# A macaron block with expert-choice feed-forward: rows fetched and added by indirect DMAs instead of one-hot products

## The chip, the cores and the metric

The kernel runs on one core of one Trainium2 chip. The metric is the device time of one execution in microseconds. Of the engines named here PE (TensorE) multiplies matrices, DVE (VectorE) and ACT (ScalarE) work on elements and read PSUM, POOL (GpSimd) works on elements in SBUF, and SP (SyncE) issues DMAs. Each engine runs its own list of instructions in order and waits on semaphores.

## The reference

The input `x` is 16 sequences of 256 tokens with 128 channels, float32. Three residual steps follow each other: half a feed-forward, a linear recurrence, and half a feed-forward with the same weights.

```python
def _L0_ffn_ref(x, gate_w, w1, w2):          # 8 experts
    cap = int(EXPERT_CAPACITY * T / E)       # 64 tokens per expert and sequence
    probs = jax.nn.softmax(jnp.einsum('BTC,CE->BTE', x, gate_w), axis=-1)
    top_p, top_idx = jax.lax.top_k(jnp.transpose(probs, (0, 2, 1)), cap)
    xin = jnp.take_along_axis(x[:, None, :, :], top_idx[..., None], axis=2)
    h = jax.nn.gelu(jnp.einsum('BElC,ECH->BElH', xin, w1), approximate=False)
    y = jnp.einsum('BElH,EHC->BElC', h, w2) * top_p[..., None]
    return jnp.zeros((B, T, C), x.dtype).at[b_idx, top_idx].add(y)

x = x + 0.5 * _L0_ffn_ref(_layernorm(x), gate_w, w1, w2)
x = x + _L0_attn_ref(_layernorm(x), W_in, b_in, log_A, B_vec, C, D)   # u = zW + b; scan over t; hC + zD
x = x + 0.5 * _L0_ffn_ref(_layernorm(x), gate_w, w1, w2)
```

Each expert picks its 64 best tokens of each sequence; a token can be picked by several experts or by none. The hidden width is 512.

## The kernel before

The 16 sequences are four groups of four. Each group goes through the feed-forward twice, so there are eight phases (0 to 3 the first pass, 4 to 7 the second). A unit is one expert in one phase: 256 slots (four sequences of 64 tokens), 64 units in all. Units 0 to 31 are the first pass.

Products of the experts are made in fp16 halves: a float32 number is split into a high half and the rest (the low half), and a product is three fp16 products, high by high and the two crossed ones. `up(n, j)` is the first product of unit n (two halves j, six matmuls each), `gelu` reads it from PSUM on ACT, `high` (ACT, for some units DVE) makes the high half of the hidden values, `h_parts` (DVE) the low half, and `down(n, j)` is the second product, again 12 matmuls a unit. `y_copy`, `turn_y` and `y_weigh` bring a pair of units back to rows of tokens and weigh them with the router's probability.

Tokens are moved by one-hot matrices. For each sequence DVE builds them from the chosen indices (`build`), PE turns them (`turn_onehot`), ACT copies them (`turned_copy`), PE multiplies them with the normalised rows (`gather`), and ACT and DVE copy the result (`xin_copy`, `low_copy`). On the way back the weighed rows are split (`y_high_copy` on ACT, `y_low` on POOL), PE multiplies them with the one-hots (`scatter`), ACT scales the sum (`o_copy`), and POOL adds it to `x` in SBUF (`x_update`). `x` stays in SBUF throughout.

Routing is done for two phases at a time, four times in all: `scores`, `softmax_diff`, `softmax_exp`, `softmax_probs`, `turn_probs`, `rows_copy`, eight rounds (`a_round`, eight maxima, their places, and their removal), `topk_double`, `turn_topk`, `topk_spread`. The layer norms are `ffn_stats`, `ffn_rstd` (POOL), `ffn_norm`, `xn_low` (POOL) and, for the recurrence, `att_stats`, `rstd_of_att` (POOL), `att_norm`; the recurrence itself is `att_turn`, `att_in_proj`, `att_scan`, `att_out_proj`, `att_add`, with `att_skip` on POOL for the product with D.

The order of all these calls is written out for each engine as a list, and the lists differ: on PE, for instance, `down` stands some two units behind `up`. A step that is late holds whatever stands behind it in its engine's list.

Of the kernel before, what the change touches and what calls it, by code (L numbers as in the profile page):

```python
# [8 lines left out]
INT32 = mybir.dt.int32  # L9
# [24 lines left out]
def macaron_kernel(nc, x_d, w_in_d, b_in_d, log_a_d, b_vec_d, c_d, d_d, gate_d, w1_d, w2_d, out_d):  # L34
# [4 lines left out]

    B, T, C = x_d.shape  # L40
# [11 lines left out]
    SLOTS = GB * CAP  # L52
    UNITS = NPH * E
    ROUNDS = CAP // 8
    BUFS = 4
    assert C == P and SLOTS == 256 and 2 * CAP == P and HC == 4 and NG == 4 and TH == 2 and E == 8
# [5 lines left out]
    Y_SCALE = 2.0 ** -15  # L62
# [5 lines left out]
    DVE_HIGH = {0: (1, 4, 7), 2: (2, 6), 4: (2, 6), 6: (1, 3, 5, 7), 7: (1, 3, 5, 7)}  # L68
    DVE_LOW_COPY = (0, 3, 5, 7)

    def on_dve(n):
        return n % E in DVE_HIGH.get(n // E, ())

    def act_highs(n):

        return sum(not on_dve(m) for m in range(n + 1))

    def low_copies(p):

        return GB * sum(k < p for k in DVE_LOW_COPY)  # L80

    ctx = ExitStack()
    with ctx:
# [9 lines left out]
        hf = w1f[:, :, :].rearrange("p e h -> p (e h)").rearrange("p (u s) -> p u s", u=BUFS)  # L93
# [6 lines left out]
        d_row = sb("d_row", [P, C])  # L100
        b_in = sb("b_in", [P, 1])
# [8 lines left out]
        iota = sb("iota", [P, T], FP16)  # L110
        half_neg = sb("half_neg", [P, CT])
        amax = sb("amax", [P, 2 * PAIRS + 1])
# [18 lines left out]
        xn = sb("xn", [P, NG, 2, GT, C], FP16)  # L131
        xt = sb("xt", [P, 2, CT, 2, P], FP16)
        za = sb("za", [P, CT, C])
        zd = sb("zd", [P, CT, C])
        zt = sb("zt", [P, CT * P])
# [16 lines left out]
        idx_s = sb("idx_s", [P, NG, PAIRS, GB])  # L152
        top_s = sb("top_s", [P, NG, PAIRS, GB])

        xo = sb("xo", [P, GB, TH, C])
        onehot = sb("onehot", [P, 3, GB, PAIRS, T], FP16)
        onehot_t = sb("onehot_t", [P, 2, TH, PAIRS * P], FP16)
        xin = sb("xin", [P, 2, 2, E, GB, CAP], FP16)
        hs = sb("hs", [P, BUFS, 2, HC * SLOTS], FP16)
        yt = sb("yt", [P, GB, 2, CAP])  # L160
        yf = sb("yf", [P, 2, GB, C])
        ys = sb("ys", [P, 2, GB, PAIRS, C], FP16)

        ps = ctx.enter_context(nc.psum_tensor("ps", [P, 8, 512], FP32))
        ATT, Y, TURN, GA, GB_BANK = 3, 4, 5, 6, 7
        att_ps, turn_ps, y_ps = ps[:, ATT, :], ps[:, TURN, :], ps[:, Y, :]
        FINAL_BANKS = [GA, GB_BANK, ATT, 0]
        gate_sum, w_sums = ps[:, 0, 0:1], (ps[:, 1, 0:1], ps[:, 2, 0:1])
# [6 lines left out]
        gate_in, w2_in, att_in = sem("gate_in"), sem("w2_in"), sem("att_in")  # L175
        w1_in = [sem(f"w1_in{k}") for k in range(2)]
        consts = sem("consts")
# [3 lines left out]
        w1_high, w2_scaled, w2_high = sem("w1_high"), sem("w2_scaled"), sem("w2_high")  # L181
        w1_split, w2_split = sem("w1_split"), sem("w2_split")
        gate_high, gate_split = sem("gate_high"), sem("gate_split")
        loga_exp = sem("loga_exp")
        dve_chain, act_chain, pool_chain = sem("dve_chain"), sem("act_chain"), sem("pool_chain")
        ln_var, ln_rstd, xn_high, xn_ready = sem("ln_var"), sem("ln_rstd"), sem("xn_high"), sem("xn_ready")
# [3 lines left out]
        topk_doubled, topk_turned, topk_read = sem("topk_doubled"), sem("topk_turned"), sem("topk_read")  # L190
        onehot_ready, turned, turned_copied = sem("onehot_ready"), sem("turned"), sem("turned_copied")
        gathered, high_copied, low_copied = sem("gathered"), sem("high_copied"), sem("low_copied")
        up_done, gelu_done, h_high, h_low = sem("up_done"), sem("gelu_done"), sem("h_high"), sem("h_low")
        down_done, y_copied = sem("down_done"), sem("y_copied")
        y_turned, y_weighed, y_high, y_split = sem("y_turned"), sem("y_weighed"), sem("y_high"), sem("y_split")
        scattered, o_copied, x_updated = sem("scattered"), sem("o_copied"), sem("x_updated")
        y_final, x_final = sem("y_final"), sem("x_final")
        att_var, att_rstd, z_ready, xd_added = sem("att_var"), sem("att_rstd"), sem("z_ready"), sem("xd_added")
        zt_ready, zt_copied, u_ready, bt_ready = sem("zt_ready"), sem("zt_copied"), sem("u_ready"), sem("bt_ready")
        hseq_ready, v_ready, v_added = sem("hseq_ready"), sem("v_ready"), sem("v_added")  # L200
        out_sent = sem("out_sent")

        def tiles_of(c):

            lo = (c % (2 * NG)) * CT
            return slice(lo, lo + CT)

# [6 lines left out]
        def _(sp):  # L214
            xv = x_d.rearrange("b (h p) c -> p (b h) c", p=P)
            ov = out_d.rearrange("b (h p) c -> p (b h) c", p=P)
            w1v = w1_d.rearrange("e c h -> c e h")
            sp.dma_start(gwf[:, :], gate_d).then_inc(gate_in, 16)
# [13 lines left out]
            for g in range(NG - 1):  # L232
                sp.wait_ge(x_updated, (NG + g + 1) * GB)
                sp.dma_start(ov[:, g * GT:(g + 1) * GT, :], x[:, g * GT:(g + 1) * GT, :]).then_inc(out_sent, 16)
            for j in range(2):
                sp.wait_ge(x_final, 2 * j + 2)
                lo = (NG - 1) * GT + j * CT
                sp.dma_start(ov[:, lo:lo + CT, :], x[:, lo:lo + CT, :]).then_inc(out_sent, 16)
            sp.wait_ge(out_sent, (NG + 1) * 16)

        @block.gpsimd
        def _(pool):
# [7 lines left out]
            nc.gpsimd.iota(iota[:, :], pattern=[[1, T]], base=0, channel_multiplier=0,  # L250
                           allow_small_or_imprecise_dtypes=True).then_inc(consts, 1)
# [16 lines left out]
            def att_skip(a):  # L268
                pool.wait_ge(z_ready, a + 1)
                if a > 0:  # L270
                    pool.wait_ge(xd_added, a)
                chain.link(nc.gpsimd.tensor_tensor(zd[:, :, :], za[:, :, :],
                                                   d_row[:, :].unsqueeze(1).broadcast_to([P, CT, C]), ALU.mult))
                xs = x[:, tiles_of(a), :]
                nc.gpsimd.tensor_tensor(xs, xs, zd[:, :, :], ALU.add).then_inc(xd_added, 1)

            def y_low(yp):
                pool.wait_ge(y_high, yp + 1)
                hi, lo = (ys[:, part, :, yp % PAIRS, :] for part in range(2))
                nc.gpsimd.tensor_tensor(lo, yf[:, yp % 2, :, :], hi, ALU.subtract).then_inc(y_split, 1)  # L280

            def x_update(sb_):
                p, b = divmod(sb_, GB)
                pool.wait_ge(o_copied, sb_ + 1)
                lo = (p % NG) * GT + b * TH
                nc.gpsimd.tensor_tensor(x[:, lo:lo + TH, :], x[:, lo:lo + TH, :], xo[:, b, :, :], ALU.add).then_inc(x_updated, 1)  # L286

            def w2_low(i):
                pool.wait_ge(w2_high, i + 1)
                for e in (2 * i, 2 * i + 1):  # L290
                    nc.gpsimd.tensor_tensor(w2s[:, 1, e, :, :], w2f[:, e, :, :], w2s[:, 0, e, :, :], ALU.subtract).then_inc(w2_split, 1)
# [114 lines left out]
        def _(act):  # L406
# [1884 lines left out]
```

## Time and profile before

| | us |
|---|---|
| median of 3 runs | 406.81 (406.51 to 408.02) |
| the profiled execution | 409.87 |
| its span, first to last instruction | 408.1 |
| PE, DVE, ACT, POOL busy | 320.6, 319.4, 296.2, 163.2 |

The busy times are sums over the whole span. Stages with different limits follow each other, so the table by stretches further down says more than these totals. PE's records overlap since matmuls are pipelined.

### The profile page before, as it was taken

To read this page: it belongs to the slowest core of one execution; us is meant where nothing else is said; L and a number is where in the kernel's file an instruction comes from. 1 tells how busy PE (TensorE), PEld (TensorE's weight loads), DVE (VectorE), ACT (ScalarE), POOL (GpSimd) and SP (SyncE) were. 2 spreads that over 40 slices of the span, in tenths; PEclk is the share of its full clock that TensorE was granted. 3 is DMA by queue.
4 is the path that set the end of the run, shared out by engine and by line. 5 is a ranking of instruction groups with operands and counts; after the bars stand their busy time and mean duration, and the time that the engine had idled before them with its cause. 6 is when DMAs were issued, how large, how long until landed. Compare 5 with 4: busy or idle time off the path is not lost.

```text
span 408.1 us, 8032 instructions
## 1 busy us (share of the span) xinstructions
PE 320.6 (79%) x3022; PEld 259.3 (64%) x3022; DVE 319.4 (78%) x865; ACT 296.2 (73%) x412; POOL 163.2 (40%) x141
## 2 busy tenths in 40 slices
PE   0420685789599789999968698998987687999995
PEld 0420443568487567779857565787876474888974
DVE  5779459956989999998688899989978890688553
ACT  1559469499886779878975269896997339988741
POOL 4508007620628535874223575442533530013151
PEclk9999999699899999999989779999999969999999
DMA  7930000000000000000000000000000101000011
GB/s 237 312 88 0 0 2 3 0 2 2 0 2 0 2 2 2 0 2 2 2 2 2 0 2 1 2 2 2 0 2 2 51 2 51 2 2 2 2 51 53
DMA packets 11494, 9.10 MB, mean 22 GB/s; under 512 B 832, under 2 KB 9408, under 8 KB 11456
## 3 DMA queue, kind: packets, MB, share of 16 engines
q1 hardware_dynamic: 11456, 8.59, 7.2%
q8 instruction: 24, 0.39, 0.4%
q14 instruction: 14, 0.11, 0.1%
HBM read 6.49 MB, written 2.10 MB: 21 GB/s over the span
## 4 chain that ended last, share of the span: by engine, by line
PE 38%; DVE 35%; ACT 13%; issue 7%; POOL 4%; DMA 1%; DVEq 0%; SPq 0%; ACTq 0%
PE ps L1668 12%; PE ps L1652 8%; PE ps L1686 7%; DVE onehot L1129 5%; DVE hs L1151 4%; PE ps L1634 4%; DVE zf L993 4%; DVE hseq L1042 3%; ACT w1f L463 3%; ACT hs L471 3%; DVE stats L982 2%; PE ps L1677 2%; DVE idx L1092 2%; PE ps L1623 2%; DVE za L993 2%
## 5 line engine op out<-in xcount | busy, mean ns | idle before, releaser
L1652 PE MATMUL ps<-xin,w1s 128*128 128x256 f16 x768 | 104.0, 275 | 6.9 <-ACT w1f L463 4.6
L1668 PE MATMUL ps<-hs,w2s 128*128 128x256 f16 x768 | 103.5, 278 | 7.0 <-DVE hs L1151 4.0
L1151 DVE SCALAR_TENSOR_TENSOR hs<-w1f,h_scale,hs 128x1024 f16<-128x1024 f32 x64 | 86.3, 1349 | 27.8 <-ACT hs L471 23.9
L463 ACT ACTIVATE w1f<-ps,gelu_scale 128x512 f32<-128x512 f32 x128 | 86.5, 694 | 9.1 <-PE ps L1652 8.4
L280 POOL TENSOR_TENSOR ys<-yf,ys 128x512 f16<-128x512 f32 x31 | 45.4, 1464 | 109.1 <-ACT ys L483 109.1
L1652 PEld LDWEIGHTS ps<-xin,w1s 128*128 128x128 f16 x768 | 73.4, 98 | 22.3 <-ACT w1f L463 7.3
L1668 PEld LDWEIGHTS ps<-hs,w2s 128*128 128x128 f16 x768 | 75.2, 100 | 19.2 <-DVE hs L1151 4.9
L471 ACT ACTIVATE hs<-w1f,h_scale 128x1024 f16<-128x1024 f32 x49 | 56.7, 1157 | 2.1 <-PE ps L1668 1.5
L1686 PE MATMUL ps<-ys,onehot 128*128 128x128 f16 x512 | 39.4, 240 | 8.1 <-ACT xo L490 6.1
L1686 PEld LDWEIGHTS ps<-ys,onehot 128*128 128x128 f16 x512 | 34.8, 109 | 12.2 <-ACT xo L490 9.8
L1634 PE MATMUL ps<-onehot_t,xn 128*128 128x512 f16 x128 | 35.5, 402 | 6.4 <-DVE xin L1137 2.6
L1129 DVE TENSOR_SCALAR onehot<-iota,idx_s 128x256 f16<-128x256 f16 x128 | 40.4, 383 | 0.1
L286 POOL TENSOR_TENSOR x<-x,xo 128x256 f32<-128x256 f32 x28 | 25.7, 919 | 34.7 <-ACT xo L490 34.5
L445 ACT COPY onehot_t<-ps 128x1024 f16<-128x1024 f16 x32 | 32.7, 1021 | 8.5 <-PE ps L1623 8.2
L256 POOL TENSOR_TENSOR rstd<-var_eps,half_neg 128x4 f32<-128x4 f32 x16 | 19.6, 1225 | 45.9 <-DVE var_eps L989 45.9
L1159 DVE TENSOR_TENSOR yf<-ps,top_s 128x512 f32<-128x512 f32 x32 | 22.0, 687 | 13.8 <-PE ps L1677 8.5
L490 ACT ACTIVATE xo<-ps,out_scale 128x256 f32<-128x256 f32 x28 | 13.3, 473 | 24.6 <-PE ps L1686 24.4
L483 ACT CAST ys<-yf 128x512 f16<-128x512 f32 x32 | 19.9, 621 | 14.0 <-DVE yf L1159 12.6
L262 POOL TENSOR_TENSOR xn<-zf,xn 128x512 f16<-128x512 f32 x16 | 20.5, 1279 | 21.6 <-DVE xn L1016 21.6
L1623 PE MATMUL ps<-ident,onehot 128*128 128x128 f16 x256 | 22.1, 236 | 6.7 <-DVE onehot L1129 3.3
L1623 PEld LDWEIGHTS ps<-ident,onehot 128*128 128x128 f16 x256 | 18.1, 107 | 13.8 <-DVE onehot L1129 7.5
L477 ACT COPY yt<-ps 128x512 f32<-128x512 f32 x32 | 18.7, 585 | 10.6 <-PE ps L1668 8.1
(111 smaller groups left out, 466.7 us busy)
## 6 DMA issues: line engine op xcount, KB each, us to landing
w1f<-in_L_ffn_w_dram SPq DMA_DIRECT2D x2, 1024.0 KB, 9.7
x<-in_L_attn_x_dram SPq DMA_DIRECT2D x3, 512.0 KB, 7.2
out_dram<-x SPq DMA_DIRECT2D x3, 512.0 KB, 3.2
x<-in_L_attn_x_dram SPq DMA_DIRECT2D x2, 256.0 KB, 3.4
out_dram<-x SPq DMA_DIRECT2D x2, 256.0 KB, 2.4
w_in<-in_L_attn_W_in_dram SPq DMA_DIRECT2D x1, 64.0 KB, 4.1
c_mat<-in_L_attn_C_dram SPq DMA_DIRECT2D x1, 64.0 KB, 3.0
d_row<-in_L_attn_D_dram SPq DMA_DIRECT2D x1, 64.0 KB, 3.4
```

Of the source, the lines that this page charges most:

```text
L280: nc.gpsimd.tensor_tensor(lo, yf[:, yp % 2, :, :], hi, ALU.subtract).then_inc(y_split, 1)
L286: nc.gpsimd.tensor_tensor(x[:, lo:lo + TH, :], x[:, lo:lo + TH, :], xo[:, b, :, :], ALU.add).then_inc(x_updated, 1)
L445: nc.scalar.copy(onehot_t[:, sb_ % 2, :, :].rearrange("p h s -> p (h s)"), ps[:, bank, :].bitcast(FP16)).then_inc(turned_copied, 1)
L463: nc.scalar.activation(hf[:, n % BUFS, j * 512:(j + 1) * 512], ps[:, (2 * n + j) % 3, :], ACT.Gelu, scale=gelu_scale[:, :]).then_inc(gelu_ ...
L471: nc.scalar.activation(hs[:, n % BUFS, 0, :], hf[:, n % BUFS, :], ACT.Copy, scale=h_scale[:, :]).then_inc(h_high, 1)
L1129: last = nc.vector.tensor_scalar(onehot[:, p % 3, b, q, :], iota[:, :], idx_s[:, p % NG, q, b:b + 1], None, ALU.is_equal)
L1151: nc.vector.scalar_tensor_tensor(hs[:, u, 1, :], hf[:, u, :], h_scale[:, :], hs[:, u, 0, :], ALU.mult, ALU.subtract).then_inc(h_low, 1)
L1623: last = nc.tensor.transpose(dst[:, h, q, :], onehot[:, p % 3, b, q, h * P:(h + 1) * P], ident16[:, :])
L1634: last = nc.tensor.matmul(ps[:, bank + part, :], xn[:, p % NG, part, b * TH + h, :], onehot_t[:, sb_ % 2, h, :], start=(h == 0), stop=(h = ...
L1652: last = nc.tensor.matmul(ps[:, (2 * n + j) % 3, m * SLOTS:(m + 1) * SLOTS], w1s[:, a, e, k4 * P:(k4 + 1) * P], xin[:, p % 2, b, e, :, :]. ...
L1668: last = nc.tensor.matmul(dst, w2s[:, a, e, k4, :], hs[:, n % BUFS, b, k4 * SLOTS:(k4 + 1) * SLOTS], start=(k4 == 0 and k == 0), stop=(k4 ...
L1686: last = nc.tensor.matmul(ps[:, bank, h * C:(h + 1) * C], onehot[:, p % 3, b, q, h * P:(h + 1) * P], ys[:, part, b, q, :], start=(h == 0 a ...
```

## The change

Tokens are no longer moved by one-hot products. SP writes the normalised rows (both halves of a row side by side) to a DRAM tensor per phase (`rows_write`). For each unit POOL issues two indirect DMAs (`fetch`) that read the 128 chosen rows each into SBUF; PE turns them (`turn_in`, one unit at a time for the first two, then two together) and ACT copies them (`xin_copy`). On the way back POOL issues two indirect DMAs per unit (`add_rows`) that add the weighed float32 rows to a tensor in DRAM: `mid` in the first pass, the output in the second. `mid` starts as a copy of the input. An add waits until the same half of the unit before has landed. SP reads `x` back from `mid` (`x_read`) for the recurrence and writes it to the output (`x_write`) after it.

In the phases 0 to 3 the units 0 to 3 of each phase (`WIDE`) take the second product in float32 from `hf` and `w2f`, without halves: four matmuls, no `high`, no `h_parts`. GELU is one instruction of 1024 elements instead of two of 512. The high half of the weights and of the first eight normalised tiles is made on ACT in one pass, the low half of the weights on DVE instead of POOL. The product with D goes to PE (`d_mat`), so `att_skip` goes. The lists of all engines are written anew; in the new DVE list the rounds of the third routing stand behind `h_parts(31)`.

```diff
+    RING = 8
+    TURNS = [(n,) for n in range(SINGLES)] + [(n, n + 1) for n in range(SINGLES, UNITS, 2)]
+    WIDE = {0: (0, 1), 1: (0, 1), 2: (0, 1), 3: (0, 1)}
...
+            def rows_write(c):
+                q, j = c // 2, c % 2
+                sp.wait_ge(xn_ready, c + 1)
+                sp.dma_start(rows_v[q][:, j * CT:(j + 1) * CT, :],
+                             xn[:, q % 2, j * CT:(j + 1) * CT, :, :].rearrange("p t s c -> p t (s c)")).then_inc(rows_out[q], 16)
+
+            def x_read(a):
+                sp.wait_ge(added[a % 2], 16 * E * (a // 2 + 1))
+                sp.dma_start(x[:, tiles_of(a), :], mv_d[:, tiles_of(a), :]).then_inc(x_back[a], 16)
...
+            def fetch(n):
+
+                p, e = divmod(n, E)
+                pool.wait_ge(placed, phases_placed(p))
+                pool.wait_ge(rows_out[p], 2 * 16)
+                if n >= RING:
+                    pool.wait_ge(in_turned, TURN_OF[n - RING] + 1)
+                for h in range(HALVES):
+                    nc.gpsimd.indirect_dma_start(out=fetched[:, n % RING, h, :], out_offset=None, in_=rows_d[p],
+                                                 in_offset=bass.IndirectOffsetOnAxis(ap=places[:, p % NG, h, e:e + 1], axis=0)
+                                                 ).then_inc(tokens_in[n % RING], 16)
+
+            def add_rows(n, h):
+
+                p, e = divmod(n, E)
+                pool.wait_ge(y_weighed, n // 2 + 1)
+                pool.wait_ge(homed, phases_placed(p))
+                if n > 0:
+                    pool.wait_ge(added[h], 16 * n)
+                else:
+                    pool.wait_ge(mid_in, 16)
+                if p >= NG and e == 0:
+                    pool.wait_ge(x_out[2 * (p % NG) + h], 16)
+                nc.gpsimd.indirect_dma_start(out=sums_d[p // NG],
+                                             out_offset=bass.IndirectOffsetOnAxis(ap=homes[:, p % NG, h, e:e + 1], axis=0),
+                                             in_=yf[:, n // 2 % 3, h, n % 2, :], in_offset=None, compute_op=ALU.add
+                                             ).then_inc(added[h], 16)
...
             def att_stats(a):
-                dve.wait_ge(x_updated, 2 * a + 2)
+                dve.wait_ge(x_back[a], 16)
...
             def y_weigh(yp):
                 p, i = divmod(yp, PAIRS)
                 dve.wait_ge(y_turned, yp + 1)
-                if yp >= 2:
-                    dve.wait_ge(y_split, yp - 1)
+                dve.wait_ge(placed, phases_placed(p))
+                if yp >= 3:
+                    for h in range(HALVES):
+                        dve.wait_ge(added[h], 16 * (2 * (yp - 3) + 2))
...
             def turn_in(k):
+
+                for n in TURNS[k]:
+                    hold(tokens_in[n % RING], 2 * 16 * (n // RING + 1))
+                hold(xt_copied, min(4, asked["xt"]))
+                hold(in_copied, asked["in"])
...
             def down(n, j):
+                    if wide(n):
+                        last = nc.tensor.matmul(dst, w2f[:, e, k4, :], hf[:, n % BUFS, slots], start=(k4 == 0), stop=(k4 == HC - 1))
```

## Rows read from the trace of the kernel before

**Rows 1.** The page: busy us and instructions by engine; the last chain by engine.

```profile
PE 320.6 (79%) x3022; PEld 259.3 (64%) x3022; DVE 319.4 (78%) x865; ACT 296.2 (73%) x412; POOL 163.2 (40%) x141
...
PE 38%; DVE 35%; ACT 13%; issue 7%; POOL 4%; DMA 1%; DVEq 0%; SPq 0%; ACTq 0%
```

**Rows 2.** First `up` (by line: ns, first and last start); end of first routing.

```profile
L1652 PE MATMUL ps<-xin,w1s x768: 269/273/421, 57.7 to 387.0; 128*128 128x256 f16 x192
...
40.53 0.17 DVE L1120 COPY idx_s<-ps 64x16 f32<-64x16 f32 x1
```

**Rows 3.** Stretches: length, busy of PE, PEld, DVE, ACT, POOL; clock, DMA share, GB/s.

```profile
57.70:225.70 168.00, 143.54 (x1380) 116.51 (x1381) 145.17 (x383) 135.73 (x186) 79.28 (x62) 0.96 0.01 1
...
251.00:399.00 148.00, 132.46 (x1267) 109.80 (x1267) 110.45 (x232) 113.41 (x162) 48.56 (x39) 0.98 0.04 12
399.00:408.10 9.10, 4.49 (x71) 4.05 (x68) 3.04 (x6) 1.20 (x2) 0.91 (x1) 0.92 0.21 59
```

**Rows 4.** Groups by line: busy us, mean ns, idle before; one-hot builds, `y_low`.

```profile
L280 POOL TENSOR_TENSOR ys<-yf,ys 128x512 f16<-128x512 f32 x31 | 45.4, 1464 | 109.1 <-ACT ys L483 109.1
...
L1129 DVE TENSOR_SCALAR onehot<-iota,idx_s 128x256 f16<-128x256 f16 x128 | 40.4, 383 | 0.1
```

**Rows 5.** PE busy in both passes, pairwise for lines L1623, L1634, L1686.

```profile
57.70:225.70 168.00, 7.32 (x96) 0.96 0.01 1
251.00:399.00 148.00, 6.55 (x80) 0.98 0.04 12
...
57.70:225.70 168.00, 12.34 (x48) 0.96 0.01 1
251.00:399.00 148.00, 12.37 (x48) 0.98 0.04 12
...
57.70:225.70 168.00, 13.60 (x192) 0.96 0.01 1
251.00:399.00 148.00, 15.05 (x192) 0.98 0.04 12
```

**Rows 6.** Prices: eight transposes, a float32 matmul, then `down` and `h_parts` by line.

```profile
346.71 0.61 PE L1623 MATMUL ps<-ident,onehot 128*128 128x128 f16 x8
...
148.11 0.91 PE ps L1726 x2
...
L1668 PE MATMUL ps<-hs,w2s 128*128 128x256 f16 x768 | 103.5, 278 | 7.0 <-DVE hs L1151 4.0
L1151 DVE SCALAR_TENSOR_TENSOR hs<-w1f,h_scale,hs 128x1024 f16<-128x1024 f32 x64 | 86.3, 1349 | 27.8 <-ACT hs L471 23.9
```

**Rows 7.** POOL: one power alone, then powers and `xn_low` by line.

```profile
5.60 1.02 POOL L256 TENSOR_TENSOR rstd<-var_eps,half_neg 128x4 f32<-128x4 f32 x1 [3.29 <-DVE var_eps L989]
...
L256 POOL TENSOR_TENSOR rstd<-var_eps,half_neg 128x4 f32<-128x4 f32 x16 | 19.6, 1225 | 45.9 <-DVE var_eps L989 45.9
L262 POOL TENSOR_TENSOR xn<-zf,xn 128x512 f16<-128x512 f32 x16 | 20.5, 1279 | 21.6 <-DVE xn L1016 21.6
```

**Rows 8.** DMAs of 64 KB: one issue on SP; KB each, us to landing.

```profile
22.02 0.43 SPq L229 DMA_DIRECT2D d_row<-in_L_attn_D_dram  x1
...
w_in<-in_L_attn_W_in_dram SPq DMA_DIRECT2D x1, 64.0 KB, 4.1
c_mat<-in_L_attn_C_dram SPq DMA_DIRECT2D x1, 64.0 KB, 3.0
```

**Rows 9.** Start and end of the third routing on DVE: start us, us.

```profile
202.15 0.29 DVE L1071 TENSOR_REDUCE ssum<-sexp 128x16 f32<-128x128 f32 x1 [0.43 <-ACT sexp L438]
...
231.44 0.17 DVE L1120 COPY idx_s<-ps 64x16 f32<-64x16 f32 x1
```

**Rows 10.** Normalising on DVE without and with POOL beside it, 13 to 16 us.

```profile
13.67 1.12 DVE L993 TENSOR_SCALAR zf<-x,mv,rstd 128x128 f32<-128x128 f32 x4
...
15.33 1.24 DVE L993 TENSOR_SCALAR zf<-x,mv,rstd 128x128 f32<-128x128 f32 x1
15.33 1.16 POOL L262 TENSOR_TENSOR xn<-zf,xn 128x512 f16<-128x512 f32 x1 [0.44 <-DVE xn L1016]
```

More of the change, by code:

```diff
@@ new lines, in _ @@
+            fetch(15)
+            add_rows(8, 0)
+            add_rows(8, 1)
+            fetch(16)
+            add_rows(9, 0)
+            add_rows(9, 1)
+            fetch(17)
+            add_rows(10, 0)
+            add_rows(10, 1)
+            fetch(18)
+            add_rows(11, 0)
+            add_rows(11, 1)
+            fetch(19)
+            add_rows(12, 0)
+            add_rows(12, 1)
+            fetch(20)
+            add_rows(13, 0)
+            add_rows(13, 1)
+            fetch(21)
@@ new lines, in _ @@
+            fetch(25)
+            add_rows(18, 0)
+            add_rows(18, 1)
+            rstd_of_att(3)
+            fetch(26)
+            add_rows(19, 0)
+            add_rows(19, 1)
+            fetch(27)
+            ffn_rstd(8)
+            fetch(28)
+            ffn_rstd(9)
+            add_rows(20, 0)
+            add_rows(20, 1)
+            fetch(29)
+            add_rows(21, 0)
+            add_rows(21, 1)
+            ffn_rstd(10)
+            fetch(30)
+            add_rows(22, 0)
@@ new lines, in _ @@
+            fetch(49)
+            add_rows(42, 0)
+            add_rows(42, 1)
+            fetch(50)
+            add_rows(43, 0)
+            add_rows(43, 1)
+            fetch(51)
+            add_rows(44, 0)
+            add_rows(44, 1)
+            fetch(52)
+            add_rows(45, 0)
+            add_rows(45, 1)
+            fetch(53)
+            add_rows(46, 0)
+            add_rows(46, 1)
+            fetch(54)
+            add_rows(47, 0)
+            add_rows(47, 1)
+            fetch(55)
@@ new lines, in _ @@
+            h_parts(22)
+            ffn_stats(9)
+            y_weigh(10)
+            att_add(2)
+            h_parts(23)
+            ffn_norm(8)
+            xn_high_part(8)
+            ffn_stats(10)
+            att_scan(3)
+            ffn_norm(9)
+            xn_high_part(9)
+            y_weigh(11)
+            att_add(3)
+            ffn_stats(11)
+            y_weigh(12)
+            h_parts(28)
+            ffn_norm(10)
+            xn_high_part(10)
+            h_parts(29)
+            att_stats(4)
@@ L1627, in gather @@
[L1627 to L1637 removed]
+                asked["topk"] += len(ROUTED[r])
@@ new lines, in _ @@
+            up(23, 0)
+            up(23, 1)
+            att_turn(2)
+            att_in_proj(2)
+            turn_in(13)
+            att_out_proj(1)
+            up(24, 0)
+            down(21, 0)
+            up(24, 1)
+            down(21, 1)
+            up(25, 0)
+            att_out_proj(2)
+            turn_y(10)
+            down(22, 0)
+            turn_in(14)
+            down(22, 1)
+            att_turn(3)
+            up(25, 1)
+            up(26, 0)
+            att_in_proj(3)
+            down(23, 0)
```

2110 lines of the change are left out of this document (914 added, 1196 removed).

## The prediction

> **What bounds the kernel now.** I read the page's totals and chain first, then the table by stretches, then single rows. No engine is full: PE is busy 79% of the span, DVE 78%, ACT 73%, and the chain that ended last is split between PE (38%) and DVE (35%) [rows 1]. So the limit moves from stage to stage. The table by stretches cuts the span at four points: the first matmul of `up` at 57.7 us [rows 2]; the last `down` of the first feed-forward pass (units 0 to 31) at 225.7; the first `up` of the second pass at 251.0; its last `down` at 399.0. PE is busy 143.5 of 168.0 us (85.4%) in the first pass and 132.5 of 148.0 (89.5%) in the second, DVE 145.2 and 110.5, and POOL only 79.3 and 48.6 [rows 3]. What the change empties is PE, DVE and ACT; what it fills is POOL, the engine with the most room. The forecast is a race between those two.
>
> **Edits whose cost is plain.** Gone are 128 one-hot builds on DVE (40.4 us), 31 subtractions on POOL (45.4) [rows 4], ACT's copies between these steps, and on PE the turning of one-hots, the gathers and the scatters: 7.3 + 12.3 + 13.6 = 33.2 us in the first pass, 6.6 + 12.4 + 15.1 = 34.0 in the second [rows 5]. PE gets back `turn_in`, four 128x128 fp16 transposes a unit; eight took 0.61 us, so 0.3 a unit, 9.8 us a pass [rows 6].
>
> Float32 for 16 units: `down` was 12 matmuls at 103.5/768 = 0.135 us, 1.62 a unit [rows 6]. It becomes 4 matmuls of 256 float32 columns. The trace has one of 512 columns, two records in 0.91 us, so 0.46 for 256 and 1.82 a unit: 0.2 dearer, 3.2 us over 16 units, all in the first pass [rows 6]. In return each such unit drops a pass of ACT and one of 1.35 us on DVE [rows 6]. The skip through D becomes 16 more float32 matmuls of 128 columns per pass, 0.23 each by the same row: 3.6 us.
>
> PE's load is then 143.5 - 33.2 + 9.8 + 3.2 + 3.6 = 126.9 us in the first pass and 132.5 - 34.0 + 9.8 = 108.3 in the second. DVE's in the first pass falls to about 145 - 48 x 0.38 (builds) - 16 x 1.35 + 8 x 1.35 (weight splits, taken over from POOL) = 116; neither DVE nor ACT bounds a stage. I cost at nothing: GELU in one piece of 1024, single weight passes, and SP's new transfers (rows to DRAM, x read back, x written out), since the DMA engines are busy 0.01 of the first pass and 0.04 of the second [rows 3]. If that cover fails, SP's list is in order, so a late `x_read` holds the `rows_write` behind it. On DVE `y_weigh` now waits for the adds of three pairs back and `att_stats` for `x_back`, with `h_parts` queued behind both; three pairs are some 25 us of POOL's work, so I cost these at nothing as well.
>
> **POOL.** The changed kernel issues 256 indirect DMAs from POOL: two `fetch` and two `add_rows` per unit. The trace of before has no DMA issued from POOL. Nearest rows: a POOL instruction on 4 elements a partition takes 1.02 us alone and 1.22 on average; on 512 elements 1.46 [rows 4, 7]. From below, SP spends 0.43 us on issuing a 64 KB DMA [rows 8], but on a queue of the hardware kind. I take **t = 1.05 us**, near the row with least data in it, and keep 0.43 and 1.46. A page bears on it, and nothing here depends on it: the Trainium skill, "DMA: Bandwidth & Descriptors", section "Specifications", gives about 1 us to the first byte of a DMA prepared by GpSimd; as an estimate of t that would give the sum below to within 7 us.
>
> Landing of 64 KB: 3.0 us for `c_mat`, 4.1 for `w_in`, both beside other loads [rows 8]. I take 3.0, since later the engines are nearly idle. The waits are in POOL's order: `add_rows(n, h)` waits until the same half of unit n-1 has landed, and behind it stand the next fetches and `ffn_rstd`/`xn_low`, for which the layer norm waits. A half is reissued after four issues, 4.2 us, against t + 3.0 = 4.05: just hidden.
>
> **The sum, stage by stage.**
> - Start. The index list is on the partitions at 40.7 in before [rows 2]. One `w1_low` and the second weight scale come ahead of it and two slow copies are no longer slowed: 42. Two issues (2.1), landing (3.0), four transposes (0.3) and a half-size copy (0.6) put the first `up` at **48** instead of 57.7.
> - First pass. PE 126.9 us at before's share of 85.4% is 148.5: last `down` at 196.5 (before 225.7). POOL: 128 x 1.05 = 134, 14 small powers x 1.22 = 17 and 8 `xn_low` x 1.28 = 10 [rows 7]: 42 + 161 = 203. Near one another; PE decides, since the last fetch stands some 25 us ahead of POOL's end.
> - Between. The second pass needs its own routing. In before it ran from 202.15 to 231.6, 29.5 us [rows 9]; after has the same eight rounds, and puts them behind `h_parts(31)` instead of among units 27 to 31. From about 193 that is 222.5. Then four issues (4.2), 3.0, turning (0.6) and a copy (1.0): `up(32)` at 231, against 251.0. PE waits here some 25 us, as DVE's rounds are next to be late.
> - Second pass. PE: 108.3 at 89.5% is 121, last `down` at 352, plus a tail like before's 9.1 [rows 3]: 361. POOL: 222.5 + 128 x 1.05 + 8.8 (three powers, four `xn_low`) + 3.0 landing = **368.7**. POOL is the later one.
>
> So the span is 234.3 + 128 t while t is under 1.12 (PE sets the first pass), and about 109 + 240 t above (POOL sets both). The profiled execution of before had a span of 408.1 and a time of 409.9, and the median is 406.8. 368.7 + 1.8 - 3.1 = 367; POOL will not be without a gap, so I say **370**. A measurement of this kernel can tell some 0.5%, 2 us, from no change.
>
> **Rivals.**
> 1. *POOL's issue is dear* (the slower side). Above t = 1.245 the second formula passes 408; at 1.46, the price of POOL's 512-element operation, the span is 460. For it: POOL's small instructions average 1.22, an indirect DMA has 128 addresses to read and to write, and an accumulating one does more. Against: the undisturbed 1.02. Chance 0.18; around 1.25 to 1.29 it ends between 408 and 419.
> 2. *POOL's issue is cheap*, t under 0.9: PE decides, 345 to 362. For it: SP's 0.43. Chance 0.17.
> 3. *DVE and POOL lock one another out.* In the prologue four normalising instructions took 1.12 us; a little later a single one took 1.24, beside an `xn_low` of 1.16 that began with it [rows 10]. If the preparation of a DMA behaves like that POOL operation, each of the 20 normalise groups after the start (1.12 each) and each of 8 casts (0.43) stops POOL for its length: 26 us, a span of 395, 385 to 400. The Trainium skill, "SBUF — State Buffer", section "SBUF: two separate sides", says just this of DMAs prepared on GpSimd: a DVE operation that uses both ports keeps it from writing descriptors. By that rule the trace's lock carries over; no row of before shows a descriptor written. Chance 0.13.
> 4. *The chain of adds.* If an accumulating write lands in 4.1 us, as `w_in` did, a half comes round every 5.15 us instead of 4.2, 30 us more in the second pass and some in the first: 385 to 420. Chance 0.08.
>
> **How the numbers follow.** The forecast (358 to 384) has 0.44, the rest is with the rivals in the order above: 0.18, 0.17, 0.13, 0.08. The range runs from 345, the low end of rival 2, to 418, which takes in rivals 3 and 4 and the near part of rival 1; about 0.17 lies outside. Slower by over 0.5%: rival 1 and half of rival 4, 0.22. Within 0.5%: 0.04. Faster: 0.74.
>
> **What would show it.** In the changed profile: POOL's DMA issues 1.0 to 1.1 us apart when nothing is waited for; the first `up` at 48; the last `down` of unit 31 near 196 and `up(32)` near 231, with `ranked` and `top` on DVE ahead of it in the chain; in the second pass PE waiting for fetched rows, and POOL never idle for long. Rival 1 shows as issues 1.25 us apart or more, rival 3 as issues that are long only beside `zf` and `za`, rival 4 as POOL waiting for `added`, rival 2 as POOL waiting for `y_weighed` or `in_turned`. What would make it wrong most: t, which enters 256 times, and the 29.5 us of routing, which could grow where DVE now stands behind `x_back`.

## The result, and the profile after

| | before | after |
|---|---|---|
| median, us | 407.34 (406.51 to 408.02, 4 runs) | 528.19 (527.78 to 530.90, 4 runs) |
| span of the profiled execution, us | 408.1 | 525.9 |
| mean granted clock of TensorE in it | 0.961 | 0.839 |

The ratio is 1.298 (95% interval 1.293 to 1.303): the changed kernel is 30% slower. The forecast was 370 with a range from 345 to 418.

The page of after, busy time by engine and the chain that ended last, beside [rows 1]:

```profile
PE 309.5 (59%) x2370; PEld 248.5 (47%) x2370; DVE 238.4 (45%) x698; ACT 232.0 (44%) x256; POOL 400.5 (76%) x306
...
POOL 54%; issue 30%; DMA 8%; SPq 4%; PE 1%; POOLq 1%; DVE 0%; DVEq 0%
POOL fetched L341 18%; POOL out_dram L356 16%; POOL mid L356 15%; DMA mid<-yf,homes 4%; SPq L267 3%; POOL xn L327 2%; POOL rstd L321 2%; DMA rows<-xn 2%; DMA out_dram<-yf,homes 1%; POOL rstd_a L331 1%; DMA x<-mid 1%; DMA fetched<-rows,places 0%; PE ps L1593 0%; SPq L268 0%; PE ps L1615 0%
```

The change did what it says: PE, DVE and ACT each lost work. POOL went from 163 to 400 us busy, and the chain, which was split between PE and DVE, is now POOL's: 54% of the span POOL works, 30% is "issue", which the profile puts down where it sees nothing that an engine waits for. The idle part of it is smaller: POOL itself stands idle as "issue" for 75.7 us (14%) before its DMAs, and much of the rest lies beside DMAs that POOL's own rows show as running. POOL's indirect DMAs by line (busy us, mean ns of one, then the idle time before them and what ended it):

```profile
L341 POOL DMA_INDIRECT fetched<-rows,places x128 | 143.9, 1124 | 58.4 <-issue 35.4 <-DVE places L1146 22.1 <-DMA mid<-yf,homes 0.6
L356 POOL DMA_INDIRECT out_dram<-yf,homes x64 | 104.8, 1638 | 23.7 <-issue 21.5 <-DMA out_dram<-yf,homes 1.9 <-DVE homes L1149 0.3
L356 POOL DMA_INDIRECT mid<-yf,homes x64 | 104.8, 1637 | 21.3 <-issue 18.8 <-DMA mid<-yf,homes 2.6
```

Busy 143.9 + 104.8 + 104.8 = 353.5 us; "issue" 35.4 + 21.5 + 18.8 = 75.7 us. Together 429 us for 256 DMAs, **1.68 us each** where the prediction had 1.05. The 429 us are 90% of the 477 between the start of the first fetch (42.6) and the end of the last add (519.3). The difference to the prediction is 256 x 0.63 = 161 us of POOL's time, and the miss is 158. That the two agree so closely is chance, since the prediction's sum took the first pass from PE and not from POOL. A steady stretch of POOL shows how it is made up (start, duration, operation, idle before):

```profile
404.54 1.59 POOL L356 DMA_INDIRECT out_dram<-yf,homes  x1 [0.30 <-issue]
406.43 1.02 POOL L341 DMA_INDIRECT fetched<-rows,places  x1 [0.31 <-issue]
407.75 0.98 POOL L341 DMA_INDIRECT fetched<-rows,places  x1 [0.30 <-issue]
409.04 1.62 POOL L356 DMA_INDIRECT out_dram<-yf,homes  x1 [0.31 <-issue]
410.97 1.59 POOL L356 DMA_INDIRECT out_dram<-yf,homes  x1 [0.30 <-issue]
412.86 1.54 POOL L341 DMA_INDIRECT fetched<-rows,places  x1 [0.30 <-issue]
```

A unit is two fetches of 1.0 and two adds of 1.6 with 0.30 us of idle time before each: 406.43 to 412.86, 6.4 us, where the prediction had 4 x 1.05 = 4.2. The last row is a longer fetch, of which more below. PE stands waiting for the rows (waits of PE, then of POOL: us in total, times, longest):

```profile
PE ps L1575 <- DMA fetched<-rows,places: 103.9, 21, 7.7
...
POOL fetched L341 <- issue: 35.4, 124, 0.3
POOL fetched L341 <- DVE places L1146: 22.1, 1, 22.1
POOL out_dram L356 <- issue: 21.5, 62, 0.7
POOL mid L356 <- issue: 18.8, 60, 0.7
...
DVE stats_a L1001 <- DMA x<-mid: 10.7, 3, 5.8
```

POOL itself waits for little: 22.1 us once, for the first list of places at the start, 14 us in all ahead of its own small steps, and 1.9 + 2.6 us for earlier adds to land. The last row is DVE's wait for `x` read back; its 5.8 us lie between the passes. The stages, cut at the first `up`, the last `down` of unit 31, the first `up` of unit 32 and the last `down`, as in [rows 3]:

```profile
48.10:262.50 214.40, 151.62 (x1142) 122.48 (x1143) 100.50 (x287) 97.38 (x105) 181.64 (x137) 0.87 0.33 58
262.50:303.60 41.10, 19.42 (x87) 13.05 (x85) 28.86 (x117) 7.74 (x10) 28.47 (x24) 0.71 0.33 55
303.60:503.40 199.80, 128.68 (x1049) 105.27 (x1046) 73.94 (x138) 99.06 (x101) 163.37 (x117) 0.82 0.29 45
503.40:525.90 22.50, 1.04 (x6) 0.42 (x4) 0.69 (x1) 0.69 (x1) 12.42 (x8) 0.58 0.29 26
```

Columns: length; busy us of PE, PEld, DVE, ACT, POOL; clock, DMA share, GB/s. Every stage is longer than in before: 214 against 168, 41 against 25, 200 against 148, 22.5 against 9.1. In the passes PE is busy 71% and 64% of the time, POOL 85% and 82%, and POOL's "issue" fills most of the rest.

### The profile page after: what moved, and what is told of

The parts are those of the page before. It is cut to its first block, busy times and chain, and to the rows that moved or that the text cites. A ratio compares the mean times of both kernels' runs of the same rounds, so it can differ in the third digit from the quotient of the medians.

```text
span 525.9 us, 6774 instructions
## 1 busy us (share of the span) xinstructions
PE 309.5 (59%) x2370; PEld 248.5 (47%) x2370; DVE 238.4 (45%) x698; ACT 232.0 (44%) x256; POOL 400.5 (76%) x306
## 4 chain that ended last, share of the span: by engine, by line
POOL 54%; issue 30%; DMA 8%; SPq 4%; PE 1%; POOLq 1%; DVE 0%; DVEq 0%
POOL fetched L341 18%; POOL out_dram L356 16%; POOL mid L356 15%; DMA mid<-yf,homes 4%; SPq L267 3%; POOL xn L327 2%; POOL rstd L321 2%; DMA rows<-xn 2%; DMA out_dram<-yf,homes 1%; POOL rstd_a L331 1%; DMA x<-mid 1%; DMA fetched<-rows,places 0%; PE ps L1593 0%; SPq L268 0%; PE ps L1615 0%
## 5 line engine op out<-in xcount | busy, mean ns | idle before, releaser
L341 POOL DMA_INDIRECT fetched<-rows,places x128 | 143.9, 1124 | 58.4 <-issue 35.4
L356 POOL DMA_INDIRECT out_dram<-yf,homes x64 | 104.8, 1638 | 23.7 <-issue 21.5
L356 POOL DMA_INDIRECT mid<-yf,homes x64 | 104.8, 1637 | 21.3 <-issue 18.8
L651 ACT ACTIVATE hf<-ps,gelu_scale 128x1024 f32<-128x1024 f32 x64 | 71.2, 1112 | 63.4 <-PE ps L1593 63.1
L1169 DVE SCALAR_TENSOR_TENSOR hs<-hf,h_scale,hs 128x1024 f16<-128x1024 f32 x48 | 65.5, 1369 | 52.0 <-ACT hs L658 37.1
L1575 PE MATMUL ps<-ident,fetched 128*128 128x128 f16 x256 | 27.2, 270 | 103.9 <-DMA fetched<-rows,places 103.9
L640 ACT COPY xin<-ps 128x1024 f16<-128x1024 f16 (+1 forms) x33 | 32.5, 984 | 106.3 <-PE ps L1575 106.2
L1179 DVE TENSOR_TENSOR yf<-ps,weights 128x512 f32<-128x512 f32 x32 | 22.1, 690 | 111.8 <-PE ps L1625 86.0
L658 ACT ACTIVATE hs<-hf,h_scale 128x1024 f16<-128x1024 f32 x48 | 55.0, 1147 | 0.6
L1612 PE MATMUL ps<-hf,w2f 128*128 128x256 f32 x128 | 38.8, 434 | 1.3 <-ACT hf L651 1.3
L1612 PEld LDWEIGHTS ps<-hf,w2f 128*128 128x128 f32 x128 | 25.6, 221 | 4.8 <-ACT hf L651 1.7
```

What stands on the lines that cost most here:

```text
L341: nc.gpsimd.indirect_dma_start(out=fetched[:, n % RING, h, :], out_offset=None, in_=rows_d[p], in_offset=bass.IndirectOffsetOnAxis(ap=plac ...
L356: nc.gpsimd.indirect_dma_start(out=sums_d[p // NG], out_offset=bass.IndirectOffsetOnAxis(ap=homes[:, p % NG, h, e:e + 1], axis=0), in_=yf[ ...
L640: nc.scalar.copy(xin[:, lo:lo + len(units), :, :].rearrange("p u a s -> p (u a s)"), in_ps.bitcast(FP16)[:, 0:len(units) * 2 * SLOTS]).the ...
L651: nc.scalar.activation(hf[:, n % BUFS, :], ps[:, lo:lo + 2, :].rearrange("p a s -> p (a s)"), ACT.Gelu, scale=gelu_scale[:, :]).then_inc(g ...
L658: nc.scalar.activation(hs[:, n % BUFS, 0, :], hf[:, n % BUFS, :], ACT.Copy, scale=h_scale[:, :]).then_inc(h_high, 1)
L1169: nc.vector.scalar_tensor_tensor(hs[:, u, 1, :], hf[:, u, :], h_scale[:, :], hs[:, u, 0, :], ALU.mult, ALU.subtract).then_inc(h_low, 1)
```

## The experiments

Times are compared with 528.2 for after, spans and sums with its 525.9. The runs of before beside the experiments gave 407 to 411. The seven changed versions of after ran once each; its own four runs lie between 527.8 and 530.9. Six experiments change POOL's issues, two touch the float32 products, and the last three put fetches alone into the kernel before.

### Half of the adds

```diff
 def add_rows(n, h):
+    if h:
+        return
...
-added = [sem(f"added{k}") for k in range(HALVES)]
+added = [sem("added")] * HALVES
```

> The changed kernel without the adds of the second half of each unit (64 of the 128 adding DMAs; half of the weighed rows are never added). Theory, POOL's issue time binds: in the changed kernel an add takes 1.64 us of POOL and 0.30 us pass before the next, so 64 x 1.94 = 124 us go: 404 us, or up to 420 if PE or the routing binds before that. Rival, the chain of landings binds (an add waits for the landing of the one before in the same half): the half that stays has the same chain, so the time stays above 515 us.

Measured: 435.6 us, span 433.8, 92 less. The waits of POOL and its adds:

```profile
POOL out_dram L359 <- DMA out_dram<-yf,homes: 21.8, 9, 2.6
POOL mid L359 <- DMA mid<-yf,homes: 13.8, 6, 2.9
...
L359 POOL DMA_INDIRECT out_dram<-yf,homes x32 | 55.3, 1728 | 31.1 <-DMA out_dram<-yf,homes 21.8 <-issue 6.7 <-DVE homes L1152 2.6
L359 POOL DMA_INDIRECT mid<-yf,homes x32 | 54.4, 1699 | 22.4 <-DMA mid<-yf,homes 13.8 <-issue 8.3 <-DVE yf L1182 0.3
```

The adds' busy time fell by 99.9 us and the "issue" before them by 25.3, 125 together, as expected. But POOL now waits 35.6 us for earlier adds to land, where it waited 4.5. These 15 waits stand where adds follow one another without fetches between, nearly all at the ends of the two passes. With one half left, an add there is followed by the next add of the same half, and the landing is no longer hidden behind the other half's issue: the adds come 4.0 to 4.1 us apart (401.15, 405.18, 409.13). 125 - 31 = 94, against 92 measured. So the issues set the time of after, as the theory said; the rival's chain of landings binds only where no fetches are issued between, and costs 31 us of the gain here.

### Half of the fetches, and adds as plain writes

```diff
-for h in range(HALVES):
+for h in range(HALVES if n < RING else 1):
     nc.gpsimd.indirect_dma_start(out=fetched[:, n % RING, h, :], ...
```

> The changed kernel that fetches the second half of a unit only for the first eight units and then uses those old rows again (56 of the 128 fetches are left out, the adds stay). Theory, POOL's issue time binds: 56 x (1.12 + 0.30) = 80 us go: about 448 us. Rival, the adds and their landings bind alone: no change, 520 to 528 us.

```diff
-in_=yf[:, n // 2 % 3, h, n % 2, :], in_offset=None, compute_op=ALU.add
+in_=yf[:, n // 2 % 3, h, n % 2, :], in_offset=None
```

> The changed kernel with the 128 adding DMAs made plain indirect writes (rows replace the sum instead of being added). Tells why an add takes 1.64 us of POOL and a fetch 1.12. If adding is what costs: the writes fall to 1.12 and 128 x 0.52 = 67 us go: about 461 us. If writing by a list of rows costs that much in itself: 1.64 stays, 528 us. Rival, the landing of an add (3.3 us) binds: landing falls to about 2.5 us and the time falls although the issue stays at 1.64.

Measured: 466.4 us (span 464.6) and 457.1 (span 455.2). The adds by line, first in write_plain:

```profile
L356 POOL DMA_INDIRECT out_dram<-yf,homes x64 | 68.6, 1072 | 24.5 <-issue 16.3 <-DMA out_dram<-yf,homes 7.6 <-DVE yf L1179 0.6
L356 POOL DMA_INDIRECT mid<-yf,homes x64 | 66.6, 1040 | 22.3 <-issue 18.5 <-DMA mid<-yf,homes 3.3 <-DVE yf L1179 0.5
```

With half of the fetches, 80 us less were expected and 62 came. Their busy time falls by 58.0 and the "issue" before them by 17.3; the adds rise by 5.5, and POOL waits 6 us longer for the variances that DVE makes. That leaves 64, and the span fell by 61. Without accumulation an add costs 1.05 us instead of 1.64, about the price of a fetch. Its 74 us of busy time show nearly in full (71). So **accumulating by itself costs POOL 0.6 us per DMA**, 75 us in all.

### No adds at all

```diff
 def add_rows(n, h):
+    return
...
-sp.wait_ge(added[a % 2], 16 * E * (a // 2 + 1))
+sp.wait_ge(y_weighed, PAIRS * (a // 2 + 1))
```

> The kernel after without any of the adds: the results of the experts are computed and weighed, but not added to the sums, and the waits for the adds fall away. POOL loses 128 x 1.94 = 248 us and is left with some 182 us of fetches and 55 us of its own. Theory (POOL's issues are the limit, and what lies behind is the work of PE at its share of about 0.86 and the routing between the passes): 48 + 150 for the first pass, some 25 between, 125 for the second and no tail: 340 to 375, which is under before's 407. Rival (PE, or the fetches with their landing, would not have gone faster than before anyway): 400 or more.

Measured: 355.5 us, span 353.6. Its stages, cut as above and with the same columns:

```profile
48.00:190.40 142.40, 131.63 (x1145) 111.07 (x1146) 94.39 (x289) 95.47 (x105) 93.23 (x82) 1.00 0.22 63
190.40:225.40 35.00, 20.19 (x84) 13.83 (x83) 28.46 (x116) 7.53 (x10) 13.33 (x13) 0.71 0.16 45
225.40:351.00 125.60, 106.63 (x1049) 91.77 (x1046) 74.32 (x138) 97.91 (x102) 68.84 (x62) 1.00 0.15 43
```

Now PE bounds both passes, at 92% and 85%, with its clock at the full 1.00. Taking 248 us of issues from POOL saved 173: beyond that point PE and the routing set the time. The 128 fetches, at 1.39 us here, are hidden. So the work that the change takes from PE, DVE and ACT would have been worth some 52 us (355 against 407), had the adds and the waits for them cost nothing; they cost 173.

### Half of the rows in every DMA

```diff
+rows = slice(0, P if n < RING else P // 2)
...
-indirect_dma_start(out=fetched[:, n % RING, h, :], ...places[:, p % NG, h, e:e + 1]
+indirect_dma_start(out=fetched[rows, n % RING, h, :], ...places[rows, p % NG, h, e:e + 1]
...
-homes[:, p % NG, h, e:e + 1] ... in_=yf[:, n // 2 % 3, h, n % 2, :]
+homes[0:P // 2, p % NG, h, e:e + 1] ... in_=yf[0:P // 2, n // 2 % 3, h, n % 2, :]
```

> The kernel after, with 64 rows instead of 128 in every indirect DMA (in all but the fetches of the first eight units): the other half of the rows is neither fetched nor added. Theory A (POOL pays per instruction): the issues stay at 1.0 and 1.6 us, the time at 515 to 530. Theory B (POOL pays per row: 128 addresses to read and to write): 0.5 us less for a fetch, 0.8 us less for an add, 112 x 0.5 + 128 x 0.8 = 158 us less on POOL, so 370 to 420, where the rest of the work takes over.

Measured: 501.8 us, span 500.0. By line:

```profile
L342 POOL DMA_INDIRECT fetched<-rows,places x128 | 137.7, 1076 | 60.1 <-issue 27.5 <-DVE places L1147 23.9 <-DMA out_dram<-yf,homes 4.9
L357 POOL DMA_INDIRECT out_dram<-yf,homes x64 | 96.3, 1504 | 22.8 <-issue 20.6 <-DMA out_dram<-yf,homes 1.1 <-DVE yf L1180 0.8
```

Half of the rows took 4% off a fetch (1124 to 1076 ns) and 8% off an add (1638 to 1504). Theory A holds nearly: POOL pays mostly for the instruction, and little for the rows in it. The time fell further than A's range, which ended at 515 (26 us, of which the two means explain 6 + 18). So 64 KB and 32 KB cost nearly the same here, and cutting each DMA into two of half the rows would nearly double the price.

### DVE's operations beside POOL's issues

```diff
-nc.vector.scalar_tensor_tensor(hs[:, u, 1, :], hf[:, u, :], h_scale[:, :], hs[:, u, 0, :],
-                               ALU.mult, ALU.subtract).then_inc(h_low, 1)
+nc.vector.tensor_scalar(hs[:, u, 1, :], hf[:, u, :], h_scale[:, :], None, ALU.mult).then_inc(h_low, 1)
```

The case in the trace of after (DVE's operation, and the fetch that starts 0.16 us after it):

```profile
71.27 0.99 POOL L341 DMA_INDIRECT fetched<-rows,places  x1 [0.30 <-issue]
72.41 1.28 DVE L1169 SCALAR_TENSOR_TENSOR hs<-hf,h_scale,hs 128x1024 f16<-128x1024 f32 x1 [3.20 <-issue]
72.57 1.94 POOL L341 DMA_INDIRECT fetched<-rows,places  x1 [0.30 <-issue]
```

Of the 256 issues in after, 83 lie beside such a subtraction (of h or of the weights), and 29 of these are long (a fetch over 1.3, an add over 1.9 us). Of the 173 others, beside other DVE work or none, not one is. Which began first tells the 29 from the other 54: all 29 began while a subtraction was already running, and with over 0.5 us of it still to come. They ended 0.8 to 0.9 us (fetches) or 1.4 to 1.5 us (adds) after the end of the subtraction, as in the rows above, where it ends at 73.69 and the fetch at 74.51. The other 54 began with less than 0.4 us of it left, at the same moment, or before it. So the issue is held until the subtraction is over.

> The kernel after, with the low half of h left out: DVE's subtraction with two inputs in SBUF (hf and hs, 48 times) becomes a scaling with one input in SBUF, which writes a second copy of the high half. In the trace of after some 30 of the 256 indirect DMAs take 0.4 to 1.0 us longer to issue than the rest, and all of these begin while a DVE operation with two inputs in SBUF runs. Theory (DVE holds up POOL's issue): 30 x 0.65 is about 20 us, so 500 to 517 against 528, and issues over 1.3 us (fetch) or 1.9 us (add) are gone. Rival (the long issues have another cause, such as the DMA engines): 522 to 530, with as many long issues as before.

Measured: 514.7 us, span 512.9: 13 less, near the upper end of what was expected.

```profile
L341 POOL DMA_INDIRECT fetched<-rows,places x128 | 136.3, 1065 | 58.5 <-issue 34.7 <-DVE places L1146 22.1 <-DMA mid<-yf,homes 0.9
L356 POOL DMA_INDIRECT out_dram<-yf,homes x64 | 104.0, 1625 | 22.8 <-issue 20.2 <-DVE yf L1178 2.0 <-DVE homes L1149 0.6
```

The issues lost 9.8 us, about half of the 20 us by which the 29 exceed the medians of their kinds. The long ones went from 29 to 15 and not to none: nearly all of these stand beside the scaling that took the subtraction's place, which has one input in SBUF and takes 0.75 us instead of 1.28, or beside the subtractions of the weights, which were left. Three of them, adds, began 1.2 to 1.5 us before the scaling and still ended just after it, so a scaling can hold an add that began first. DVE does hold up POOL's issues, then, by an operation on 1024 elements and not only by one with two inputs, and leaving out the subtraction of h is worth some 13 us of the 121.

### The float32 products

```diff
-WIDE = {0: (0, 1), 1: (0, 1), 2: (0, 1), 3: (0, 1)}
+WIDE = {}
```

(with `high` and `h_parts` of these units put back into the orders of ACT and DVE)

> The changed kernel without the float32 second product: all units in fp16 halves, with the ACT and DVE passes that this needs. Theory, POOL binds: 523 to 533 us, as POOL's list is the same. Rival, the float32 matmuls on PE (64 of 0.6 us) are part of the loss: 515 us or less. Rival the other way, they relieve ACT and DVE (16 x 2.5 us) where these bind: 540 us or more.

Measured: 547.1 us, 19 slower than after and in the range of the second rival. But PE's waits show where that comes from:

```profile
PE ps L1647 <- DVE hs L1185: 50.5, 17, 12.2
```

50 us of waiting for `h_parts`, at the places that were chosen for it, against 4.4 in after. So this run can't tell the worth of the products from that of the order. The other way round, with the float32 products of 12 of the 16 units alone in the kernel before:

```diff
+if wide(n):
+    last = nc.tensor.matmul(dst, w2f[:, e, k4, :], hf[:, n % HB, k4 * SLOTS:(k4 + 1) * SLOTS],
+                            start=(k4 == 0), stop=(k4 == HC - 1))
+    continue
```

> The kernel before with the second part of the change alone: the second product of units 0 to 3 of the first three phases (12 units; the fourth phase keeps its halves, as its products stand too far behind for the ring of hf) is taken in float32 from the weights and from the output of GELU, and these units' halves of h are not made; hf gets a fifth buffer. PE pays 12 x (2.43 - 1.62) = 9.7 us more, by after's 0.61 us for a pair of records, and DVE and ACT lose 12 x 1.35 and some 9 x 1.15 us. Theory (the float32 products are no cause of the loss): between 397 and 417, most likely within 5 us of before's 407. Rival (they are a good part of the 121 us): above 430.

Measured: 408.7 us (10 runs) against 409.0 (13 runs), ratio 0.998 (0.996 to 1.001). In before, the float32 products of these 12 units neither gain nor cost anything that can be measured.

### Fetching alone

The kernel before with `fetch` and `turn_in` in the place of the gathers; the scatter by one-hots stays. The orders of POOL and PE around the fetches were derived from before's.

```diff
-def turn_onehot(sb_): ...
-def gather(sb_): ...
+def fetch(n): ...           # POOL, two indirect DMAs
+def gather(m): ...          # PE, 16 transposes for two units
...
-tensor_tensor(w2s[:, 1, e, :, :], w2f[:, e, :, :], w2s[:, 0, e, :, :], ALU.subtract)     # POOL
+tensor_tensor(w2s[:, 1, pair, :, :], w2f[:, pair, :, :], w2s[:, 0, pair, :, :], ALU.subtract)  # DVE
```

> The kernel before with the first part of the change alone: the rows are written to DRAM and fetched by two indirect DMAs per unit, which four transposes per unit turn on PE; the turning of one-hots, the gathers and the copies between them are gone, and one-hots are built for the scatter alone, which stays as in before. POOL keeps its own 163 us less 9 of w2 (which DVE takes) and gets 128 x 1.42 = 182 us; PE loses 19.6 - 9.8 us in the first pass and 18.9 - 9.8 in the second. Theory (issues on POOL are harmless as long as POOL isn't full, and the change lost its time by putting 430 us of them there): first up at 48, first pass 134 / 0.855 = 156 us, some 20 between, 123 / 0.895 = 138 and a tail of 9: 355 to 390. Rival (POOL at some 340 of 370 us is so full that y_low and x_update come late everywhere): 390 to 430.

Measured: 442.4 us, ratio 1.082 (1.067 to 1.098): even the rival's range is missed. Three of its stages are units 16 to 31, 32 to 47 and 48 to 63 (from `up` to `up`; columns as above):

```profile
154.00:219.00 65.00, 54.38 (x538) 46.19 (x539) 48.39 (x104) 47.92 (x66) 49.59 (x42) 0.92 0.14 38
...
270.00:332.00 62.00, 50.37 (x464) 42.07 (x463) 46.25 (x115) 44.25 (x60) 46.39 (x39) 0.86 0.15 41
...
371.00:418.00 47.00, 41.62 (x393) 35.88 (x391) 26.62 (x25) 38.37 (x54) 34.95 (x31) 0.96 0.17 46
```

In before the first `up` of these units ran from 149 to 202, 251 to 300 and 345 to 385 us: 53, 49 and 40 us against 65, 62 and 47. A fetch costs 1.4 us as in after (1107 ns and "issue"). In all three stages POOL is busy three quarters of the time without the idle 0.3 us per DMA. What stands behind the fetches on its queue is late: over the span DVE waits 16.8 us for the powers, where it waited 2.1 in before. PE waits 14.2 us for fetched rows, and hardly for `y_low` (0.8). That is not the whole loss of 34 us. Before's order starts `up` early and leaves `down` for the end of a pass, and that order may no longer fit; no run shows it. Whether another order makes fetching pay is open.

With fetches in the first phase alone, 16 DMAs on an idle POOL:

> The kernel before with indirect fetches in the first phase alone: 16 of them, while POOL has nothing else to do; phases two to eight gather by one-hots as before, and all adds are before's. The first up no longer waits for four one-hot builds, turns, copies and gathers. Theory (an indirect DMA of 1.3 us pays where POOL is idle and the fetched rows are on the path): first up at 49 instead of 57.7, and 4 to 9 us off the end: 398 to 403. Rival (the start is not on the path, as the second routing on DVE sets the time of unit 16): 405 to 409. Third: the 16 issues delay POOL's other work of this stage (four powers, four xn_low, the low halves of w2), and with them the second routing: above 410.

Measured: 413.3 us, ratio 1.011 (1.003 to 1.018). The first `up` starts at 49 instead of 58, but unit 8 at 102 instead of 97, and the second routing writes its first list at 130 instead of 126. The time lies in the range of the third theory. Then with another order in that phase:

```diff
 fetch(3)
+xn_low(4)
+xn_low(5)
+ffn_rstd(6)
+ffn_rstd(7)
+fetch(4)
 w2_low(0)
-xn_low(4)
-fetch(4)
...
```

> The same computation as fetch_first, with another order in the first phase: POOL takes the four powers of the next layer norm between the first and the second half of the fetches and the low halves of w2 behind them, and PE, ACT and DVE take the second pair of units before the last gathers of the next phase. In fetch_first DVE stood 6.65 us for a power that was queued behind eight fetches, and the second routing ended at 130 instead of 126. Theory (it was POOL's order that gave back the 9 us of the start): the second routing ends at 118 to 124, the time is 397 to 404. Rival (the start isn't on the path: DVE's eight rounds and PE's work up to unit 16 set it anyway): 405 to 412.

Measured: 412.2 us, ratio 1.011 (1.003 to 1.020): no gain either. The stretch from the first `up` to shortly before unit 8, first here (unit 8 starts at 100.5), then in before (97.1):

```profile
49.00:98.00 49.00, 34.84 (x293) 26.19 (x294) 25.08 (x68) 33.21 (x40) 26.32 (x24) 0.86 0.07 17
```

```profile
57.70:97.00 39.30, 30.18 (x289) 22.95 (x289) 30.75 (x91) 33.27 (x42) 16.34 (x14) 0.91 0.00 1
```

The 9 us of the start are spent as waiting: ACT does the same 33 us of work, PE 35 instead of 30 at a lower clock, in 49 us instead of 39. PE waits 7.9 us here for the copies of turned rows, DVE 9.7 for scores and 7.4 for the first `y`. The second routing writes its first list at 129. DVE's wait of 6.65 us for a power, which fetch_first had here, is gone and the time is the same, so that wait alone was not what gave the 9 us back. In neither order is an earlier first `up` worth anything, as unit 8 starts later than in before and not sooner.

## Why the prediction was wrong

- **The step that failed is t**, the price of an indirect DMA on POOL, which entered 256 times. It was taken as 1.05, with 0.43 and 1.46 as the ends [rows 4, 7, 8]. Measured: 1.0 for an undisturbed fetch, but 0.30 us of idle time before each next issue, which no row of before could show, and 0.6 more for an accumulating one; issues held up by DVE add the rest. 1.42 and 1.94, on average 1.68. That 1.05 is near the 1.0 of a fetch is luck: the row it came from is a power of 4 elements, another operation. With 1.68 the prediction's own formula, 109 + 240 t, gives a span of 512, 14 below the 525.9; these 14 were not taken apart.
- **The upper end was no bound.** 1.46 is what POOL needs for an operation on 512 elements a partition [rows 4], another kind of work. Nothing in the trace of before limits what an indirect DMA costs from above. The range should have been open on that side.
- **Rival 1 was the right one**, at a price outside its own range: it took t to 1.29, or 1.46 at most.
- **Rival 2** falls with t over 0.9. **Rival 4** falls for after, where the waits for landed adds come to 4.5 us. Its landing of 4.1 us was not met: the adds land in 3.3. The times to landing count from the start of the issue, so that t + 3.0 and the rival's 1.05 + 4.1 have the issue in them twice. Where adds follow one another without fetches, a half comes round every 4.0 to 4.1 us (264.06, 268.11, 272.11 between the passes). In the steady stretch it is reissued after 6.4, so the landing is hidden. The 35.6 us in adds_half arise nearly all at the ends of the passes, which the rival didn't have.
- **Rival 3** exists with another partner and a smaller price: 13 us by no_lock, not 26. The normalising operations that it named lengthen no issue (17 stand beside one and no subtraction; the longest fetch among them took 1.11 us, the longest add 1.71); the subtractions of 1024 elements do. The Trainium skill, "SBUF — State Buffer", section "SBUF: two separate sides", names DVE operations in a two-port mode, and those with two inputs in SBUF against a GpSimd operation that reads SBUF, as the ones that shut GpSimd out. The trace agrees in that all 29 long issues stand beside an operation with two inputs in SBUF; it doesn't show that two inputs are needed, since 15 long ones were left in no_lock, most of them beside a scaling with one input.
- **Stages.** The index list at 42 (the first fetch was issued at 42.6) and the first `up` at 48 (48.1) were right, the second in part by luck: the second fetch began 1.5 us after the first and not 1.05, and its rows were there 2.7 us after its start, issue included, where 1.05 + 3.0 were allowed. `up(32)` was to start at 231 and did at 303.6: the first pass was POOL's and not PE's, and behind its last `down` POOL first issued the ten adds of units 27 to 31 (261.9 to 283.1 us). Only when they had landed could SP read `x` back (282.9 to 286.0), a transfer that was costed at nothing. DVE had finished its last round at 280.3 and stood 5.8 us for `x`, with the end of the routing queued behind `att_stats`, so that the places came at 289.8 and `fetch(32)` at 291. The prediction had named this queue as what could make the routing grow. The gap between the passes became 41 us and not 35.
- **PE's load.** The table by stages has PE busy 152 us in the first pass, where 127 was worked out. A wide `down` takes 2.43 us (64 float32 products in 38.8 us of busy time) and not 1.82, 10 us in all, and the products with D took 6.9 us there, where 3.6 were worked out. The clock is lower as well, 0.87 against 0.96. None of these decides anything: POOL does, and no_adds shows PE's part of the forecast right in size: 142 and 126 us for the two passes, where 148.5 and 121 were worked out.

## What to carry to other kernels

Count the instructions that a change puts on one queue before anything else: 256 DMAs at an unknown price are a bet on that price, and where no trace shows the operation, the nearest compute instruction is no upper bound for it. Add what stands between two issues to the duration of one. An engine that looks idle over the span (POOL at 40%) may not have that room if its queue is also where short operations wait that others need next; fetch_only points to that and doesn't prove it. And a long issue can be another engine's doing: ask which of the two began first.

## What the runs showed of the hardware

- An indirect DMA of 128 rows costs POOL 1.0 us and 0.30 us before the next one; behind a compute instruction of POOL the gap is 0.19 (median). With 64 rows it is 0.95 (medians). An accumulating one costs 1.59, with 64 rows 1.44; the same write without accumulation 1.0. Between 64 and 128 rows most of the price is that of the instruction.
- A DVE subtraction of 1024 elements with two inputs in SBUF that is already running holds up an indirect DMA's issue until it ends (29 of 42 that began during one were long; none of the 41 that began before one).
- Fetches landed in 2.5 us and accumulating writes in 3.3 us (medians; 2.4 and 2.9 with 64 rows), from issue:

```profile
fetched<-rows,places POOLq DMA_INDIRECT x128, 2.5
...
mid<-yf,homes POOLq DMA_INDIRECT x64, 3.3
```

- TensorE's granted clock went roughly with how much of the span PE was busy: 0.97 over no_adds (76%), where it was 1.00 in both passes, 0.96 in before (79%), 0.91 in adds_half (65%) and fetch_only (70%), 0.84 in after (59%). 1.00 is 2.4 GHz, and the means below it are mixtures with the level of 1.2 GHz: 0.71 in the 41 us between the passes of after, in which PE worked for 19. PE also takes longer over its products where the clock is lower: 0.296 us for a record of `up` in after, 0.275 in before.
